# Starting the expert part: gather offsets from the token table, a later weight load, and TensorE multiplying zeros during the wait

**Profile.** How to read it: one execution, slowest core, us unless ns; L and a number is a source line. 1 busy time by engine, 2 the same in 40 slices (tenths; PEclk the granted TensorE clock), 3 DMA queues, 4 the chain that set the end, 5 groups by cost and what they waited for, 6 DMA issues and landing times. The chain is left out here.

```text
span 573.9 us, 11233 instructions
## 1 busy us (share of the span) xinstructions
PE 508.0 (89%) x3437; PEld 474.1 (83%) x3437; DVE 343.3 (60%) x983; ACT 234.9 (41%) x524; POOL 254.7 (44%) x303
## 2 busy tenths in 40 slices
PE   4986775481999999999999999999999999999980
PEld 2765663241999999999999999999999999999980
DVE  6588889883566566554665564566466566553520
ACT  1145556220545345534444453454445345533320
POOL 8146566105114454535354455435535454543332
PEclk9998786555999999999999999999999999999996
DMA  6425553106114523442343244245224522232121
GB/s 176 143 82 180 184 185 130 57 1 212 33 20 112 130 47 104 88 96 46 109 121 60 36 125 119 48 110 128 46 46 110 127 48 47 41 55 27 19 29 22
DMA packets 40135, 50.20 MB, mean 87 GB/s; under 512 B 4512, under 2 KB 35848, under 8 KB 40096
## 3 DMA queue, kind: packets, MB, share of 16 engines
q0 software_dynamic: 13280, 18.05, 18.2%
q1 hardware_dynamic: 22592, 27.38, 14.9%
q10 hardware_dynamic: 4224, 4.33, 2.3%
HBM read 32.14 MB, written 17.60 MB: 87 GB/s over the span
## 5 line engine op out<-in xcount | busy, mean ns | idle before, releaser
L503 POOL DMA_INDIRECT out_dram<-y_out,unit_token x72 | 116.6, 1620 | 205.6 <-ACT y_out L618 102.3
L604 ACT ACTIVATE h_f<-bank,b1T 128x384 f32<-128x384 f32 (+1 forms) x192 | 106.8, 559 | 190.3 <-PE bank L1193 182.1
L953 DVE CAST h_hi<-h_f 128x384 fp32r<-128x384 f32 (+1 forms) x192 | 72.1, 376 | 172.0 <-ACT h_f L604 170.4
L1210 PE MATMUL bank<-w_hi,h_hi 128*128 128x256 f32 (+1 forms) x576 | 163.4, 284 | 0.0
L1211 PE MATMUL bank<-w_lo,h_hi 128*128 128x256 f32 (+1 forms) x576 | 161.1, 280 | 0.0
L1212 PE MATMUL bank<-w_hi,h_lo 128*128 128x256 f32 (+1 forms) x576 | 160.7, 279 | 0.0
L1189 PE MATMUL bank<-in_hi,w_hi 128*128 128x384 f32 (+1 forms) x384 | 127.2, 331 | 0.7 <-ACT in_hi L595 0.7
L1193 PE MATMUL bank<-in_lo,w_hi 128*128 128x384 f32 (+1 forms) x384 | 126.2, 329 | 0.0
L1190 PE MATMUL bank<-in_hi,w_lo 128*128 128x384 f32 (+1 forms) x384 | 126.1, 328 | 0.0
L1211 PEld LDWEIGHTS bank<-w_lo,h_hi 128*128 128x128 f32 (+1 forms) x576 | 104.2, 181 | 0.8
L1210 PEld LDWEIGHTS bank<-w_hi,h_hi 128*128 128x128 f32 (+1 forms) x576 | 104.2, 181 | 0.5
(11 more groups left out here) (168 smaller groups left out, 518.8 us busy)
## 6 DMA issues: line engine op xcount, KB each, us to landing
w_raw<-in_L_ffn_W_dram SPq DMA_DIRECT2D x16, 1024.0 KB, 5.2
rows_scratch<-rows ACTq DMA_DIRECT2D x8, 528.0 KB, 3.0
x_sb<-in_x_dram SPq DMA_DIRECT2D x16, 256.0 KB, 2.9
out_dram<-x SPq DMA_DIRECT2D x16, 256.0 KB, 3.0
gathered<-rows_scratch,unit_token POOLq DMA_INDIRECT x72, 2.9
out_dram<-y_out,unit_token POOLq DMA_INDIRECT x72, 3.8
b_wide<-in_L_ffn_b_dram SPq DMA_DIRECT2D x8, 128.0 KB, 3.2
wq_sb<-in_L_xattn_Wq_dram SPq DMA_DIRECT2D x1, 256.0 KB, 3.2
```

The lines of the kernel that those rows point to most:

```text
L503: pool.indirect_dma_start(out[:, :], bass.IndirectOffsetOnAxis(ap=unit_token[0:n_rows, u, j:j + 1], axis=0), y_out[0:n_rows, j, :], None, ...
L604: act.activation(h_f32[:, chunk % 3, 0:N], ps_up[chunk % 3][:, 0:N], ACT.Gelu, bias=cols(b1T, HC * e + c, 1)).then_inc(gelu_made, 1)
L953: dve.tensor_copy(h_hi[u % 2][:, c, 0:N], h_f32[:, chunk % 3, 0:N]).then_inc(h_hi_made, 1)
L1210: pe.matmul(to, hi, w2_hi[par][:, c, :], start=(c == 0), stop=False)
```

**Timings so far.**

- time, median of 3 runs: 575.86 us (575.46 to 579.55)
- time of the profiled execution: 576.03 us
- span of the profiled execution: 573.9 us
- TensorE matmul busy: 508.0 us (89%)
- mean granted TensorE clock: 0.931 of full
- VectorE, ScalarE, GpSimd busy: 60%, 41%, 44%
- last matmul of the table begins: 128.64 us
- load of the second expert's W1, W2 issued: 128.36 us, 133.52 us
- first load of the gelu's table on ScalarE: 145.56 us, 1.28 us long

**Task.**

```python
x = x + xattn(layernorm(x), ctx, Wq, bq, Wk, bk, Wv, bv)
xf = layernorm(x).reshape(T, D)                  # T 4096, D 256
gates = softmax(xf @ Wg.T)                       # E 8
topw, topi = top_k(gates, 2)
C = int(round(2 * T * 1.05 / E))
...                                              # place of each token in its expert's list
buf = zeros((E, C + 1, D)).at[e_ord, pos].add(xf[tok_ord])[:, :C]
h = gelu(einsum('ecd,edh->ech', buf, W1) + b1[:, None, :])   # H 1024
y = einsum('ech,ehd->ecd', h, W2) + b2[:, None, :]
...                                              # weighted by the gates, added to x
```

**Change tried.** The first nine gathers (units 0 to 2) read their offsets straight from `slot_token`, and the copies to `unit_token` follow them. Unit 0's three gathers signal a semaphore each, and TensorE transposes each tile as it lands. The SyncE queue waits for unit 1's rows before it begins with the second expert's weights. One gelu on a single column is run by ScalarE before it waits for the first rows. After the table TensorE multiplies zeros 18 times, 128x128 by 512 columns in bf16, into a bank that the up product overwrites.

```diff
+        trash_gelu = sb("trash_gelu", [P, 1])
...
+        first_in = [sem(f"first_in{i}") for i in range(UT)]
+        gelu_loaded = sem("gelu_loaded")
...
+            sp.wait_ge(rows_in[1], 16 * UT)
             steps_of_part3(sp, step3)
...
             pool.wait_ge(slots_ready, 1)
             for u in range(3):
+                for j in range(UT):
+                    n_rows = tile_rows(u, j)
+                    pool.indirect_dma_start(
+                        gathered[0:n_rows, u, j, :], None, rows_dram[:, :],
+                        bass.IndirectOffsetOnAxis(ap=slot_token[0:n_rows, UT * u + j:UT * u + j + 1], axis=0),
+                    ).then_inc(rows_in[u] if u else first_in[j], 16)
+            for u in range(3):
                 unit_tokens(0, u)
-                for j in range(UT):
-                    gather(0, u, j)
...
+            act.wait_ge(small_copied, 3)
+            act.activation(trash_gelu[:], b1T[:, 0:1], ACT.Gelu).then_inc(gelu_loaded, 1)
...
-            act.wait_ge(small_copied, 3)
             input_high(0, 0)
...
-                pe.wait_ge(rows_in[ring], 16 * UT * (2 * it + u // 3 + 1))
+                pe.wait_ge(rows_in[ring], 16 * UT * (2 * it + u // 3 + (ring > 0)))
...
-            turn(0, 0)
+            pe.wait_ge(table_made, 1)
+            for _ in range(18):
+                pe.matmul(bank[0][:], zeros_bf[:, 0:P], zeros_bf[:, 0:P].rearrange("p (o n) -> p o n", o=1).to_broadcast([P, 4, P]), start=True, stop=True)
+            for j in range(UT):
+                pe.wait_ge(first_in[j], 16)
+                for k in range(KD):
+                    ins = pe.transpose(ps_turn[k][:, j * P:(j + 1) * P], gathered[:, 0, j, k * P:(k + 1) * P], ident[:])
+            ins.then_inc(turned, 1)
```

**Outcome.** The kernel now needs 0.57% less time.

| | before | after |
|---|---|---|
| median of 20 runs | 578.20 us | 574.42 us |
| lowest and highest | 575.03 to 583.09 us | 573.18 to 579.05 us |
| profiled execution, its time and span | 576.03, 573.9 us | 574.46, 572.4 us |
| mean granted TensorE clock in the profile | 0.931 | 0.938 |

The ratio of the times is 0.9943, with a 95% interval of 0.9921 to 0.9965: faster by 3.3 us, between 2.0 and 4.6 us, where 6.0 us were forecast. The lowest runs of the two are 1.85 us apart and the profiled ones 1.57 us.

What follows compares the result with a forecast made beforehand. TensorE was taken as the bound from the token table's end to the matmuls' end; gathers 3.9, transposes 1.0 and clock 1.1 us sum to 6.0 us, so 569.9 us, 8 times in 10 between 568.3 and 571.9 us.

Steps and rivals of the forecast that it cites:

- transposes by tile: Unit 0's six transposes took 1.54 us in a row; only the last tile's two would follow the last landing: 1.0 us won.
- the clock term: Unit 0's first up matmuls: zeros raise the clock before the rows land, saving 1.5 us less 0.4 us waiting: 1.1 us.
- the gathers' term: Unit 0's third gather, issued earlier without the offset copy and with the weights waiting, lands at 137.0 us: 3.9 us won.
- wait for the low parts: In unit 0 the first group of matmuls would wait about 0.4 us for VectorE's low parts.
- one for one: TensorE is busy without a break from the first up matmul, so all time won ahead of it should reach the end.
- its stated alternative: At unit 0's start: if the clock falls again while TensorE waits for the rows, the time is 571.0 us.
- the removal of the copy: Ahead of the first gathers: without GpSimd's offset copy the third gather goes out about 1.15 us earlier, at 134.2 us.
- the stated rival: At the start: nine gathers land as late as before, held by their own queue, and zeros hold TensorE: 577 us.

**Why the prediction was wrong.**

It forecast 6.0 us won, as 3.9 us from the gathers, 1.0 us from transposes by tile and 1.1 us from a raised clock. The runs gave 3.3 us by the ratio of the times (2.0 to 4.6 us), and 1.5 us by the two traces. Direction and mechanism of the start were right. What failed was above all the step from the start to the whole kernel, and with it the clock term and part of the gathers' term. By the two traces:

| step | forecast | measured |
|---|---|---|
| last gather of unit 0 in use earlier | 3.9 us | 3.37 us |
| transposes by tile | 1.0 us | 1.10 us |
| wait for the rounded inputs | 0 | 0.05 us |
| clock, and wait for the low parts, in unit 0 | 1.1 us | -0.32 us |
| unit 1 to the last matmul | 0 | -2.31 us |
| behind the last matmul | 0 | -0.39 us |
| sum | 6.0 us | 1.50 us |

**The main cause of the measured gain: the second expert's weights no longer travel with the first gathers.** With the wait that holds them back taken out of the changed kernel, and nothing else, the last of the first three gathers was in use 6.35 us after its issue instead of 2.82 us, the first up matmul came at 142.02 us instead of 138.66 us, and the kernel took 577.14 us against 575.9 us for the kernel before. All of the gain was gone. (It ended above the kernel before because the loss of the next point was still in it.)

**The main cause of what is missing, and the step that failed most: "one for one". A tensor of four bytes a partition moved the others.** The prediction said that what is won ahead of the first up matmul "should reach the end one for one", because TensorE has no gap behind it. It put the change of pace at nothing, without a reason. A busy engine is not one at a fixed pace. The scratch for the early gelu sits in front of the gathered rows and moves them and all tensors behind them by 32 bytes, and from unit 1 to the last matmul TensorE needs 405.69 us instead of 403.38 us. With the kernel before and only a 32-byte pad in that place it needs 405.26 us, and the kernel takes 578.3 us instead of 575.9 us. With every instruction of the change and the tensors in their old places it needs 403.48 us, and the kernel takes 572.88 us against 576.55 us. So the shift costs about 1.9 us in the traces, and the other 0.4 us are one gather of unit 5 that landed late in the trace of the change alone (TensorE waits 0.23 us for it), which may be chance. Of the whole times only those with the pad alone show the cost clear of noise (ratio 1.0058, 1.0028 to 1.0088). The down matmuls start farther apart on average: 138.8 us instead of 137.2 us for 1,152 of them, so 120.5 ns instead of 119.1 ns each; the up matmuls got 1.2 ns faster on average (118.4 us instead of 119.3 us for 720). By line the trace after shows the down matmuls, and they were 284, 280 and 279 ns long before; mean ns stands behind the busy us:

```profile
L1221 PE MATMUL bank<-w_hi,h_hi 128*128 128x256 f32 (+1 forms) x576 | 164.7, 286 | 0.0
L1222 PE MATMUL bank<-w_lo,h_hi 128*128 128x256 f32 (+1 forms) x576 | 162.4, 282 | 0.0
L1223 PE MATMUL bank<-w_hi,h_lo 128*128 128x256 f32 (+1 forms) x576 | 162.2, 282 | 0.0
```

Why the place matters is not shown. It is not the remainder of the address in 64 bytes alone: moved by 64 bytes instead of 32 the stretch of 18 units took 310.94 us, between the 310.00 us of the old place and the 311.3 us of the 32-byte shift, with the down matmuls as slow as under the latter. The experts' weights did not move; of what TensorE reads in these units the gathered rows, their high and low parts, and those of the gelu's output moved. Which of these does it, and whether it is TensorE's own reads or the engines that write beside it, was not tried.

**The clock term (1.1 us) was wrong; the clock fell again, as its stated alternative allowed.** The alternative had the clock fall while TensorE waits for the rows, and the term at nothing. The 18 zero matmuls ended at 135.04 us. TensorE then waited 0.84 and 0.82 us for the next two tiles and 0.66 us for the rounded inputs, with 0.44 us of transposes after each tile. The clock, at 1.00 from 133 us, fell to 0.50 from 139.8 to 143.2 us, not in the wait but 1.1 us into the up products. As many microseconds ran at half rate as before the change (3.4 us against 3.0 us), and unit 0 took 10.87 us instead of 10.55 us. The changed kernel was not run without the 18 zeros, so what they are worth in it is not shown. With eight more zero matmuls in those pauses the clock stayed up, unit 0 took 9.34 us, and the span fell from 572.4 to 570.4 us, 1.5 us of it in unit 0. The Trainium skill, TensorE: Matmul & The Clock Gate, section "HAM oscillation — how this bites in real kernels", tells of a kernel whose waits for data between short bursts of matmuls are long enough to drop the clock, so that the next burst starts slow. The traces agree in that the clock fell behind the waits (0.50 from 139.8 us) and stayed at 1.00 once they were filled. They differ in that none of the waits was longer than 0.84 us, and that the up matmuls began at 1.00.

**The gathers (3.9 us) came out at 3.37 us and the transposes (1.0 us) at 1.10 us.** The third gather was issued at 134.74 us, not at the 134.2 us forecast. The step that failed here is the removal of the copy: it was taken to save 1.15 us, but GpSimd's first gather follows the table by 0.94 us where the copy followed it by about 0.2 us, so 0.62 us were saved (135.36 to 134.74). The 2.8 us from issue to use were right, and so was the reason: the stated rival, that the gathers' own queue and not the weights held them, is refuted by the 6.35 us with the weights back beside them. The transposes by tile did as forecast: 0.44 us at the end instead of 1.54 us.

**Behind the last matmul** 0.39 us were lost, which the prediction did not look at. From the last matmul to the end the four kernels with the later weights took 17.1 to 17.2 us, those without the wait for them 16.8 to 16.9 us. Why is not shown.

**The early gelu** moved a table load of 1.28 us to 125.5 us. Before, it had run beside slow matmuls without a wait of TensorE, so no gain was forecast for it; it was not run alone. Its scratch tensor is what cost the 1.9 us.

**What to carry to other kernels.**

Where a kernel is limited by TensorE over hundreds of microseconds, give new scratch a place that moves nothing, in padding or behind the tensors in use, and compare the pace of the steady part before and after a change, not only the part that was changed: 32 bytes took back 1.9 of the 4.5 us won at the start here. Hold back bulk loads that nobody needs yet while a short gather is on the critical path. If TensorE is to be kept fast with zeros, fill the pauses up to the first real matmul too: with zeros that stopped 3.6 us ahead of it 3.4 us of real work ran at half rate, and with all three pauses filled none did. Whether fewer would do was not tried. And a gain of 1 to 2 us in a kernel whose runs spread over 5 us or more is read from traces and repeated runs of a pair, not from two medians.

**What the runs showed of the hardware that was not expected.**

- In this kernel the pace of back-to-back matmuls depends on where their tensors lie in the on-chip memory, by 1.2 to 1.4 ns a matmul and with opposite signs for up (faster) and down (slower) under the 32-byte shift, and it repeats: two traces of one layout gave 310.00 us twice.
- One load of 1 MB, issued 1.2 us ahead of a gather of 128 rows, stretched the gather from 2.8 to 6.3 us, issue to landing; the load of 1 MB ahead of that one had landed before the gather was issued.
- The clock in the first 40 us differs between executions of like kernels, and may be one source of the spread of the times: of the change's 20 runs the five above 576 us had a mean granted clock of 0.922 to 0.932, the fifteen below 575 us of 0.934 to 0.939 but for one of 0.924. In the trace with the tensors moved by 64 bytes, whose own time was 575.43 us while its lowest run took 572.45 us, the clock fell early and the zeros began at 131.36 us instead of 129.09 us. Its windows first, then those of the change:

```profile
25.00:31.50 6.50, 6.50 (x25) 4.97 (x24) 4.12 (x17) 3.01 (x13) 1.39 (x4) 0.54 0.00 0
```

```profile
25.00:31.50 6.50, 6.50 (x41) 4.82 (x41) 4.67 (x19) 3.13 (x13) 2.10 (x5) 1.00 0.02 4
```

TensorE ran 25 matmuls in the first and 41 in the second. This was seen in one trace and not tried.
